# A DLRM tower with a two-layer interaction network: stack, outer operands, squares and second layer in another order

### Which function is being tuned?

```python
e = stack of 39 embedding rows per sample          # 512 x 39 x 16
x0 = h = e
for W in (W0, W1):                                 # the two interaction layers, 128 outputs each
    h = einsum('bfd,bqd,hfq->bhd', x0, h, W)
    outs.append(h)
z = concat(outs, axis=1).sum(over d)               # 512 x 256
h = relu(concat([z, dense_ctx], 1) @ W_top1 + b_top1)   # 272 -> 512
h = relu(h @ W_top2 + b_top2)                           # 512 -> 256
y = h @ W_top3                                          # 256 -> 1
```

### Which lines change?

In VectorE's step, `stack_parts` of block n+1 leaves the end of step n-1 and comes between `multiply(n, 1)` and `take_lo(n, 1)` of step n. In TensorE's step, the outer operands of block n+1 are placed after the low parts, beside the middle, instead of after `turn`; the third outer operand of block n+1 is placed at the end of step n, behind the squares, which follow the rows. The second layer's 13 fields of a step are contracted in one piece at its end; `top2` also goes there, and `top3` into the next step after `turn`. The filler matmuls (`keep_warm`) wait for another semaphore, and those of step 4 are left out. The waits for the second layer's and the tower's weights are put at their first use. ScalarE's `take_second` of step 1 goes ahead of `take_h1t`, and `keep_y` into the next step.

```diff
--- before.py
+++ after.py
@@ -58,7 +58,6 @@
 M1, M2 = TOP1 // P, TOP2 // P
 TOP1_HALVES = (range(0, M1 // 2), range(M1 // 2, M1))
 
-Z2_CUTS = (0, 6, 8, FIELDS // 3)
 EARLY = 1
 DMAS_IN = 16
 ID_ROWS = BATCH // 64
@@ -493,8 +492,8 @@
                 multiply(n, k, 1, False)
                 if first:
                     take_rest(n + 1, k + 1, False)
-                if first:
                     take_third(n + 1, k + 1)
+                if more:
                     stack_parts(n + 1, k + 1, False)
                 take_lo(n, 1, False)
                 if more:
@@ -508,7 +507,6 @@
                     spread_rows(n + 1, k + 1)
                 if more > 1:
                     take_third(n + 2, k + 2)
-                    stack_parts(n + 2, k + 2, False)
                 for c, u in MADE.get(n, ()):
                     one_hot_columns(c, u)
 
@@ -680,9 +678,11 @@
                 else:
                     keep_outer(n, k, 1, False)
                 square(n, k, False)
-                take_h1t(n - 1)
                 if first:
                     take_second(n + 1, k + 1)
+                take_h1t(n - 1)
+                if c and k % CHUNK_BLOCKS == 1:
+                    keep_y(c - 1)
                 take_hi(n, 1, False)
                 if mlp:
                     keep_top1(c, 0)
@@ -713,8 +713,6 @@
                 if more and n + 1 < SPREAD_BY_ACT:
                     spread_rows(n + 1, k + 1)
                 keep_h1(n, False)
-                if mlp:
-                    keep_y(c)
 
             def keep_hot(c):
 
@@ -751,8 +749,9 @@
             spread_rows(0, 0)
             for n in range(EARLY):
                 early_step(n)
-            act.wait_ge(top_loaded, 5 * DMAS_IN)
             for n in range(EARLY, BLOCKS):
+                if n == DENSE_STEP:
+                    act.wait_ge(top_loaded, 5 * DMAS_IN)
                 c = (n - 1) // CHUNK_BLOCKS
                 step(n, n, (n + 1) // 2, c, c - 1 if c else None, BLOCKS - 1 - n)
                 if n == DENSE_STEP:
@@ -895,6 +894,8 @@
             def z2(c, fields):
 
                 if fields[0] == 0:
+                    if c == 0:
+                        pe.wait_ge(w1_loaded, DMAS_IN)
                     pe.wait_ge(sums_ready, SUMS * CHUNK_BLOCKS * (c + 1))
                     pe.wait_ge(top_free, c + 1)
                     pe.wait_ge(hot_ready, CHUNKS)
@@ -906,6 +907,8 @@
 
             def top1(c, half):
                 if half == 0:
+                    if c == 0:
+                        pe.wait_ge(top_loaded, 5 * DMAS_IN)
                     pe.wait_ge(z2_ready, c + 1)
                 else:
                     pe.wait_ge(top1_ready, M1 * c + len(TOP1_HALVES[0]))
@@ -967,29 +970,19 @@
                 if mlp and c == 0:
                     pe.wait_ge(dense_split, 2)
 
-                def some_z2(i):
-
-                    if c is not None and phase:
-                        first = (phase - 1) * Z2_CUTS[-1]
-                        z2(c, range(first + Z2_CUTS[i], first + Z2_CUTS[i + 1]))
-
                 first = n == EARLY
                 if first:
                     layer_hi(n, 0, False)
-                else:
-                    place_outer(n, k, 1, False)
                 if mlp:
                     top1(c, 0)
-                some_z2(0)
                 turn(n - 1, n + 1)
-                if not last and not first:
-                    place_outer(n + 1, k + 1, 0, False)
+                if c and phase == 1:
+                    top3(c - 1)
                 if not first:
                     layer_hi(n, 0, False)
                 layer_lo(n, 0)
-                if first:
+                if not last:
                     place_outer(n + 1, k + 1, 0, False)
-                if not last:
                     place_middle(n + 1, k + 1, False)
 
                 def between(phase):
@@ -1000,23 +993,22 @@
                         layer_lo(n, 1)
                         for c_, u in LOOKED_UP.get(n, ()):
                             look_up(c_, u)
-                        some_z2(1)
                     else:
                         if not last:
                             place_rows(n + 1, k + 1)
-                        if mlp:
-                            for m in range(M2):
-                                top2(c, m)
-                        some_z2(2)
 
                 sum_over_d(n - 1, k - 1, between)
                 layer_squares(n)
-                if n <= CHUNK_BLOCKS:
-
-                    pe.wait_ge(product_ready, 4 * (n + 1))
-                    keep_warm(5, outer_ps[:, 2, :])
+                if not last:
+                    place_outer(n + 1, k + 1, 1, False)
+                if n < CHUNK_BLOCKS:
+                    pe.wait_ge(sums_ready, SUMS * (n - 1) + 3)
+                    keep_warm(5, sums_ps[:, 0, :])
                 if mlp:
-                    top3(c)
+                    for m in range(M2):
+                        top2(c, m)
+                elif c is not None:
+                    z2(c, range((phase - 1) * FIELDS // 3, phase * FIELDS // 3))
 
             def last_step(n, c):
 
@@ -1083,8 +1075,6 @@
             pe.wait_ge(ident_loaded, DMAS_IN)
             for n in range(EARLY):
                 early_step(n)
-            pe.wait_ge(w1_loaded, DMAS_IN)
-            pe.wait_ge(top_loaded, 5 * DMAS_IN)
             for n in range(EARLY, BLOCKS):
                 c = (n - 1) // CHUNK_BLOCKS
                 step(n, n, (n - 1) // 2, c - 1 if c else None, n == BLOCKS - 1)
```

### What does the profiler show before the change?

How to read it: one execution, slowest core, us unless ns; L and a number is a source line. 1 busy time by engine, 2 the same in 40 slices (tenths; PEclk the granted TensorE clock), 3 DMA queues, 4 the chain that set the end, 5 groups by cost and what they waited for, 6 DMA issues and landing times.

```text
span 236.1 us, 4153 instructions
## 1 busy us (share of the span) xinstructions
PE 206.6 (88%) x1488; PEld 152.7 (65%) x1488; DVE 173.3 (73%) x250; ACT 155.4 (66%) x327; POOL 139.9 (59%) x132
## 2 busy tenths in 40 slices
PE   0753894898988899999899899999998999999996
PEld 0231551555554577878677678787877787878995
DVE  4497996378989889898998778989878789731000
ACT  2514746486868778797887877878787868736103
POOL 3777778777777777777787777777776000000000
PEclk9975897699999999999999999999999999999999
DMA  4751695100000100010000010100000000000000
GB/s 121 155 202 14 177 386 154 11 11 13 4 10 7 12 8 9 6 16 6 9 8 10 6 12 6 12 7 10 7 8 7 0 0 3 0 0 4 0 3 0
DMA packets 9305, 8.47 MB, mean 36 GB/s; under 512 B 5507, under 2 KB 8195, under 8 KB 9156
## 3 DMA queue, kind: packets, MB, share of 16 engines
q1 hardware_dynamic: 4760, 6.64, 9.1%
q0 software_dynamic: 4096, 1.06, 4.9%
q10 hardware_dynamic: 428, 0.50, 0.8%
HBM read 7.85 MB, written 0.01 MB: 33 GB/s over the span
## 4 chain that ended last, share of the span: by engine, by line
PE 57%; DVE 5%; ACT 4%; issue 3%; DVEq 0%; ACTq 0%
PE top_ps L902 9%; PE sums_ps L877 7%; PE h_ps L845 7%; PE h_ps L852 6%; PE h_ps L846 6%; PE h_ps L1049 4%; PE outer_ps L829 3%; PE top_ps L928 2%; PE turn_ps L868 2%; PE top_ps L915 1%; PE top_ps L920 1%; ACT products_hi L550 1%; PE turn_ps L807 1%; DVE stack L415 1%; PE h_ps L840 1%
## 5 line engine op out<-in xcount | busy, mean ns | idle before, releaser
L324 POOL DMA_INDIRECT emb<-table,rows_sb x128 | 139.7, 1091 | 42.0 <-issue 38.7
L444 DVE TENSOR_TENSOR products_lo<-products,products_hi 128x1024 fp32r<-128x1024 f32 (+1 forms) x54 | 53.2, 1006 | 19.5 <-ACT products_hi L550 16.6
L550 ACT ACTIVATE products_hi<-products 128x1024 fp32r<-128x1024 f32 (+1 forms) x54 | 46.5, 880 | 14.7 <-issue 9.3
L845 PE MATMUL h_ps<-products_hi,w_hi 128*128 128x512 f32 x86 | 41.9, 487 | 0.0
L432 DVE TENSOR_TENSOR products<-outer_ps,kept 128x1024 f32<-128x1024 f32 x32 | 38.8, 1211 | 2.6 <-ACT kept L550 1.9
L550 ACT ACTIVATE sums<-sums_ps 128x320 f32<-128x320 f32 x61 | 26.6, 437 | 12.3 <-PE sums_ps L877 11.3
L846 PE MATMUL h_ps<-products_hi,w_lo 128*128 128x512 f32 x86 | 34.3, 399 | 0.0
L902 PE MATMUL top_ps<-sums,w_sb 128*128 128x128 f32 x234 | 31.4, 279 | 0.5 <-issue 0.5
L902 PEld LDWEIGHTS top_ps<-sums,w_sb 128*128 128x128 f32 x234 | 29.4, 192 | 2.4 <-issue 1.2
L852 PE MATMUL h_ps<-products_lo,w_hi 128*128 128x512 f32 x86 | 26.0, 405 | 0.0
L877 PE MATMUL sums_ps<-diag,h1t 64*128 64x160 f32 x248 | 25.2, 322 | 0.0
(11 more groups left out here) (109 smaller groups left out, 285.9 us busy)
## 6 DMA issues: line engine op xcount, KB each, us to landing
w_sb<-w SPq DMA_DIRECT2D x1, 2496.0 KB, 12.0
emb<-table,rows_sb POOLq DMA_INDIRECT x128
wtop_sb<-wtop SPq DMA_DIRECT2D x2, 512.0 KB
parts<-hot_sb SPq DMA_DIRECT2D x45, 7.0 KB, 1.8
hot_all<-rows_dram SPq DMA_DIRECT2D x1, 672.0 KB
sums<-hot_table ACTq DMA_DIRECT2D x1, 464.0 KB, 3.9
sums<-w_ab SPq DMA_DIRECT2D x1, 448.0 KB, 5.3
sums<-w_ba SPq DMA_DIRECT2D x1, 448.0 KB, 6.3
```

The costliest lines, as they stand in the source:

```text
L324: nc.gpsimd.indirect_dma_start(emb[k][:, j, :], None, table, bass.IndirectOffsetOnAxis(ap=rows_sb[:, n, j:j + 1], axis=0),).then_inc(gathe ...
L444: nc.vector.tensor_tensor(products_lo[h][:, tiles, :], products[h][:, tiles, :], products_hi[h][:, tiles, :].bitcast(F32), ALU.subtract).t ...
L550: return nc.scalar.activation(out_, in_, ACT.Copy)
L845: nc.tensor.matmul(h1_ps[:], w0_hi[:, w, :], hi, start=(w == 0 and not exact), stop=False)
```

### How fast was the old version?

| | |
|---|---|
| time, median of 3 | 236.96 us (236.66 to 237.45) |
| the profiled execution | 237.91 us, span 236.1 us |
| TensorE busy | 206.6 us (88%) |
| VectorE busy | 173.3 us (73%) |
| ScalarE busy | 155.4 us (66%) |
| GpSimd busy | 139.9 us (59%) |
| second layer, L902 | 234 matmuls, 31.4 us |
| relus of top2, L650 | 0.63 us for two |
| ScalarE copy of sums, L550 | 61 of 437 ns |
| ScalarE copy of outer operands, L550 | 32 of 589 ns |

### What was expected?

It took TensorE to bound the kernel from block 5 on, with waits deciding around the change's other places. Sum: 236.96 - 2 (head) + 3 (stack) + 3 (tower steps) - 0.5 (fillers), about 240; predicted 239.6 us, range 234.5 to 243.

### Did it help?

Slower: a run takes 3.2% more time than it did.

The changed kernel takes 244.92 us (median of 4 runs, 243.68 to 245.15) against 237.09 us (236.66 to 237.45) before: a ratio of 1.0321, 95% interval 1.0281 to 1.036. The profiled execution took 244.83 us with a span of 243.0 us, 6.9 us more than before.

The account below looks back on a forecast made before the run.

Parts of the forecast that it names:

- The head: Step 1: weight wait moves to first use; first outer placement at about 43 us, 3 us gained, perhaps 1 lost again.
- The stack in steps 2 to 4: VectorE's stack, now behind the late multiply, ends after TensorE reaches the middle: about 1 us a step, some 3 lost.
- The rival: One-hots move up too, stack never waited for, head's 3 us stay whole: about 234 us; chance of faster 0.28.
- The tower steps: End of two tower steps: transpose right behind top2 waits for ScalarE; 1.5 us lost each, 3 us in all.
- the copy of z: Ahead of top1: with second-layer fields in one piece, their copy stands open, about 0.4 us.
- The failed step: Steps 5 to 7: the sum, 236.96 - 2 + 3 + 3 - 0.5, has no separate term for them.
- The fillers of step 4: TensorE in step 4: five filler matmuls are left out, counted as 0.5 us gained.

### Why was the prediction right in direction and too small?

The prediction was 239.6 us with a range of 234.5 to 243, slower the likeliest; its own sum comes to 240.5 us. The kernel took 244.92 us.

The main cause of the loss is that two pieces of work were moved to where TensorE must wait for them, or away from where they filled a wait: VectorE's stack behind its multiply, and the second layer and the tower's later layers to the end of the step. With the stack put back alone the kernel took 241.05 us, with the second layer and the tower put back alone 240.27 us, with both 234.29 us. The rest of the change does not slow the kernel: that last kernel is at 0.9867 of the kernel before (95% interval 0.9819 to 0.9915).

Point by point:

- The head, where the wait for the second layer's weights went to their first use: "3 us gained, of which perhaps 1 us is lost again", with the first outer placement at about 43 us. The mechanism was right: the placement stands at 43.21 us instead of 46.09. The transpose of step 2 stands only 1.1 us sooner, not 2. TensorE had been idle for 4.56 us, and from 43.2 to 48.0 us its granted clock was 0.51, which is its lower level of 1.2 GHz; the eight summing matmuls behind the placement took 1.44 us there instead of 0.81. The Trainium skill's page "Perfetto Trace Analysis", section "Matmul Optimizations", says that it is important "that matmuls execute back-to-back in batches", because the engine scales its power with utilization; this stretch agrees, with 0.51 behind the idle time. With the head's part of the change alone, the kernel before took 236.81 us. In its profiled execution (237.96 us) the lead of 2.4 us at step 2 was gone by step 5, since ScalarE then waited 0.78, 1.02 and 1.00 us for gathered rows: there a lead in the head was worth no more than the gathers had in hand.
- The stack in steps 2 to 4: "about 1 us a step, some 3 us in all". The waits were 1.50, 1.25 and 0.70 us, and from the transpose of step 2 to that of step 5 the kernel lost 2.3 us; with only the stack put back this stretch was 2.5 us shorter. The mechanism was right, the size slightly too large. The rival, that the one-hot tiles move up with everything else so that the stack is never waited for, did not happen: they did move up, by 1.8 us in step 2, but so had TensorE, which stood ready for the stack at 55.90 us.
- The tower steps: "near 2 us idle instead of 1", the copy of z open for 0.4 us, the stack for another 0.4. Measured 1.73 us, 0.46 and 0.37 us, 0.26 and 0.34 us; each chunk of four blocks lost 1.1 to 1.2 us, against the 1.5 us forecast. The mechanism was right, the size slightly too large.
- The failed step: the sum puts nothing on steps 5 to 7, where no tower runs, but for 0.4 us of the copy of z; there the changed kernel lost 3.5 us from the transpose of step 5 to that of step 8, on top of 1.2 us behind at step 5. The prediction saw the h copy's delay behind tower steps only. Taking the second layer's parts together also takes away the six fields that ran ahead of step 5, so TensorE stood idle there for 2.26 us, and each step's fields stand one place later, until step 7 has 26 of the second layer's instructions where it had 14 (12 of them took 1.50 us). Counted from transpose to transpose, step 7 took 13.65 us instead of 11.48: these fields, the stack, which came 1.27 us late because VectorE splits the dense inputs first, and the wait for z (0.46 us), less a wait of 0.75 us for ScalarE's copy of outer operands, which is gone. The fields and the tower's order weigh most: with the second layer and the tower put back alone step 7 took 12.21 us, with the stack put back alone still 13.46, since there two other waits, of 0.31 and 0.46 us, come up where the stack's was. Step 5 took 12.29 us instead of 10.85: behind the gap the granted clock was 0.54 from 92.4 to 96.0 us, and two kernels that had 1.00 there (with step 4's fillers put back, and with top2, top3 and the y copy put back) took 11.09. Whether these 1.2 us are in the median loss is open: the gap was not followed by it in every kernel, and filling it with idle matmuls left the median at 245.00 us, though only that kernel's fastest execution has a trace.
- The fillers of step 4, "less 0.5": nothing was gained by leaving them out, as the kernel takes 245.00 us with them and 244.92 without.

Left open: the clock's share of the median loss; whether the two moves cost more together than alone (by the medians, undoing both gives 10.6 us where the two alone give 3.9 and 4.65, by the profiled spans 10.0 where they give 4.2 and 6.1); and how much the outer operands beside the middle save.

### What carries over to other kernels?

Where engines run in order, work that nobody waits for (here the fields of the second layer) is worth most cut small and put just ahead of a wait; gathered in one piece it frees nothing, and each wait it used to fill comes to light. Before moving a producer behind another task of its engine, set its new end beside the time at which its consumer arrives, in every kind of step: the steps that carry extra work (one-hot tiles, the dense split) are where it comes late. And a lead won in the head can be lost to the next supply that runs at its own pace, as here 2.4 us were to the gathers in one traced execution; look for that supply's margin before counting the lead.

### What did the runs show of the hardware beyond what was expected?

TensorE's granted clock behind an idle time of the same length was not the same in two executions: 0.54 over 3.6 us behind 2.26 us of idle time in the changed kernel, and 1.00 behind 2.27 us in the kernel with only top2, top3 and the y copy put back, whose program is the same up to there. With only the stack put back it was 0.56 from 87.4 to 91.1 us, behind 2.03 us of idle time. Behind the idle time of step 1 it was 0.51 for the next 4.8 us in the changed kernel (4.56 us idle) and 0.50 for 5 us with top2, top3 and the y copy put back (4.06 us idle), but 0.72 on the mean from 42.8 to 48.0 us with the head's part alone (4.02 us idle).
